# Expert rows padded to 256 and worked off in pairs of tiles, the first layer in rounded halves

## The edit

The padding goes to multiples of 256, and a unit is a pair of tiles of one expert. 17 are always worked off and up to 6 more if the data asks for them; the unused of these come first in the order and are skipped. The first layer takes the weights and the turned rows as two halves each (a rounded value and the rest) of type float32r, and runs hi x hi + lo x hi + hi x lo with 256 columns moving; ScalarE and VectorE make the halves. ScalarE now normalizes the rows. A unit has two gathers and two scatters of 128 rows. The kernel has no other kind of unit. The sorting sequence on VectorE has other steps: after the slots it works out a key of each token and each tile and compares these (46 tiles x 32 instead of 40 x 32). TensorE's filling products ahead of the expert stage go from 16 to 4, and GpSimd waits for the scatter indices before its first gather.

```diff
-TILES = TOKENS // P + E - 1
-AHEAD = 8
+PMIN = TOKENS // (2 * P)
+NP = PMIN + E - 1
+OPT = NP - PMIN
+UNITS = NP
+TPAD = 2 * NP
+AHEAD = 4
 NQ = 4
...
+            def gather(u):
+
+                loaded, count = rows_loaded(u)
+                each = 16 * len(tiles_of(u))
+                if count > each:
+                    pool.wait_ge(loaded, count - each)
+                for t in tiles_of(u):
+                    pool.indirect_dma_start(rows[:, t, :], None, x1_rows,
+                                            bass.IndirectOffsetOnAxis(gather_at[:, t:t + 1], 0)).then_inc(loaded, 16)
+
+            def scatter(u):
+                pool.wait_ge(v_y, u + 1)
+                landed = g_outopt[u] if u < OPT else g_out
+                for t in tiles_of(u):
+                    pool.indirect_dma_start(out, bass.IndirectOffsetOnAxis(scatter_at[:, t:t + 1], 0), rows[:, t, 0:D], None,
+                                            bounds_check=TOKENS - 1, oob_is_err=False).then_inc(landed, 16)
+
+            def landed(u):
+                pool.wait_ge(g_outopt[u], 32)
+
+            used = load_units(pool)
+            pool.wait_ge(v_gat, 1)
+            pool.wait_ge(s_rows, 16 * NG)
+            pool.wait_ge(v_sca, 1)
+            for u in range(NP):
+                where_used(pool, used, u, gather, None)
+                where_used(pool, used, u - AHEAD, scatter, None)
+            for u in range(NP - AHEAD, NP):
+                scatter(u)
+                if u == NP - 1:
+                    for v in range(OPT):
+                        where_used(pool, used, v, landed, None)
+            pool.wait_ge(g_out, 32 * PMIN)
 
         @block.scalar
...
+            def scale_rows(u):
+
+                odd = u % 2
+                act.wait_ge(*rows_loaded(u))
+                if u >= 2:
+                    act.wait_ge(p_ht, u - 1)
+                for i, t in enumerate(tiles_of(u)):
+                    row = rows[:, t, :]
+                    last = act.activation(hg[:, odd, i, :], row[:, 0:D], ACT.Identity, bias=row[:, SHIFT:SHIFT + 1], scale=row[:, RSTD:RSTD + 1])
+                last.then_inc(a_hg, 1)
+            def weights_hi(u):
+
+                act.wait_ge(*expert_loaded(u))
+                if u >= NH:
+                    act.wait_ge(p_gate, banks_before(u - NH + 1))
+                act.activation(whi[:, u % NH, :], wexp[:, u % NW, :], ACT.Copy).then_inc(a_whi, 1)
...
+                act.sem_inc(a_sa, 1)
+
+            for k in range(-2, UNITS):
+                where_used(act, used, k, silu(0), no_silu)
+                if k + 2 < NP:
+                    where_used(act, used, k + 2, weights_hi, no_hi)
+                if k < NP:
+                    where_used(act, used, k, silu(1), no_silu)
+                where_used(act, used, k + 1, copy_input, no_input)
+                where_used(act, used, k + 2, scale_rows, no_scale)
...
+            def gate(i):
+                def part(u):
+                    odd = u % 2
+                    dve.wait_ge(p_gate, 2 * u + i + 1)
+                    dve.wait_ge(a_sa, 2 * u + i + 1)
+                    if u >= 2:
+                        dve.wait_ge(p_y, u - 1)
+                    dve.tensor_tensor(u_all[:, odd, i * F:(i + 1) * F], ps_gate[i][:, :], sa[:, i, :], ALU.mult).then_inc(v_u, 1)
+                return part
+
+            u_all = u
+            def input_lo(u):
+
+                odd = u % 2
+                dve.wait_ge(a_ht, u + 1)
+                if u >= 2:
+                    dve.wait_ge(p_gate, banks_before(u - 1))
+                dve.tensor_tensor(htlo[:, odd, :], ps_ht[odd][:, 0:2 * P], hthi[:, odd, :].bitcast(F32), ALU.subtract).then_inc(v_htlo, 1)
+            def weights_lo(u):
+
+                dve.wait_ge(a_whi, u + 1)
+                if u >= NH:
+                    dve.wait_ge(p_gate, banks_before(u - NH + 1))
+                dve.tensor_tensor(wlo[:, u % NH, :], wexp[:, u % NW, :], whi[:, u % NH, :].bitcast(F32), ALU.subtract).then_inc(v_wlo, 1)
+            def result(u):
+
+                dve.wait_ge(p_y, u + 1)
+                for i, t in enumerate(tiles_of(u)):
+                    row = rows[:, t, :]
+                    last = dve.scalar_tensor_tensor(row[:, 0:D], ps_y[u % 2][:, i * D:(i + 1) * D], row[:, PROB:PROB + 1], row[:, 0:D],
+                                                    ALU.mult, ALU.add)
+                last.then_inc(v_y, 1)
...
+            for k in range(-2, UNITS + 2):
+                where_used(dve, used, k - 2, result, no_result)
+                where_used(dve, used, k, gate(0), no_gate)
+                if k < NP:
+                    where_used(dve, used, k, gate(1), no_gate)
+                if k + 1 < NP:
+                    where_used(dve, used, k + 1, input_lo, no_input_lo)
+                if k + 2 < NP:
+                    where_used(dve, used, k + 2, weights_lo, no_lo)
...
-            keep_clock(16, bank[3])
-            pe.wait_ge(v_te, 1)
+            keep_clock(4, bank[3])
+            used = load_units(pe)
...
+            def turn_input(u):
+
+                pe.wait_ge(a_hg, u + 1)
+                if u >= 2:
+                    pe.wait_ge(v_htlo, u - 1)
+                for i in range(len(tiles_of(u))):
+                    last = pe.transpose(ps_ht[u % 2][:, i * P:(i + 1) * P], hg[:, u % 2, i, :], ident)
+                last.then_inc(p_ht, 1)
+            def first_layer(n):
+                odd = n % 2
+                pe.wait_ge(v_htlo, n + 1)
+                pe.wait_ge(v_wlo, n + 1)
+                hi, lo = whi[:, n % NH, :], wlo[:, n % NH, :]
+                for i in range(2):
+                    if n >= 1:
+                        pe.wait_ge(v_u, 2 * (n - 1) + i + 1)
+                    for ps, c0, full in ((ps_a[i], 2 * i, p_a), (ps_gate[i], FC + 2 * i, p_gate)):
+                        for c in range(2):
+                            cols = slice((c0 + c) * P, (c0 + c + 1) * P)
+                            to = ps[:, c * 2 * P:(c + 1) * 2 * P]
+                            pe.matmul(to, hi[:, cols], hthi[:, odd, :], start=True, stop=False)
+                            pe.matmul(to, lo[:, cols], hthi[:, odd, :], start=False, stop=False)
+                            last = pe.matmul(to, hi[:, cols], htlo[:, odd, :], start=False, stop=True)
+                        last.then_inc(full, 1)
+
+            def no_first(n):
+                keep_clock(1, bank[3])
+                pe.sem_inc(p_a, 2)
+                pe.sem_inc(p_gate, 2)
+
+            def second_layer(n):
+                odd = n % 2
+                e = pe.value_load(unit_expert[0:1, n:n + 1], min_val=0, max_val=E - 1)
+                pe.wait_ge(v_u, banks_before(n + 1))
+                if n >= 2:
+                    pe.wait_ge(v_y, n - 1)
+                width = P * len(tiles_of(n))
+                for i in range(len(tiles_of(n))):
+                    for c in range(FC):
+                        last = pe.matmul(ps_y[odd][:, i * D:(i + 1) * D], u[:, odd, c * width + i * P:c * width + (i + 1) * P],
+                                         w2s[:, bass.ds(e * (FC * D) + c * D, D)], start=(c == 0), stop=(c == FC - 1))
                 last.then_inc(p_y, 1)
 
...
+            def no_second(n):
+                pe.sem_inc(p_y, 1)
+
+            for k in range(-1, UNITS + 1):
+                where_used(pe, used, k, first_layer, no_first)
+                where_used(pe, used, k + 1, turn_input, no_turn)
+                where_used(pe, used, k - 1, second_layer, no_second)
```

More of the change, by code:

```diff
@@ L66 @@
 C_ONE = C_EM + E
-C_ALL = C_ONE + E
+C_THR = C_ONE + E
+C_BASE = C_THR + NP
+C_ALL = C_BASE + 2 * NP
 def constants():
@@ L146, in build @@
         lsum = sb("lsum", [P, B], F32, early)
-        emin = sb("emin", [P, B], F32, early)
         early.close()
         pre = sb("pre", [P, E, B])
[L152 to L155, removed]
         tok = sb("tok", [P, E])
+        quot = sb("quot", [P, E])
+        units = sb("units", [P, E])
+        uend = sb("uend", [P, E])
+        keyd = sb("keyd", [P, E])
+        ucmp = sb("ucmp", [P, NP, E])
+        ukey = sb("ukey", [P, NP, E])
+        ksum = sb("ksum", [P, NP])
+        usum = sb("usum", [P, NP])
+        tkey = sb("tkey", [P, TPAD], BF16)
         sl1 = sb("sl1", [P, E, B])
-        sl2 = sb("sl2", [P, E, B])
         sl3 = sb("sl3", [P, E, B])
@@ L171, in build @@
         bmat = sb("bmat", [P, P, B], BF16)
-        rows = sb("rows", [P, TILES, ROW])
-        hg = sb("hg", [P, 2, D])
-        ht = sb("ht", [P, 2, P])
+        rows = sb("rows", [P, TPAD, ROW])
+        hg = sb("hg", [P, 2, 2, D])
+        hthi = sb("hthi", [P, 2, 2 * P], F32R)
+        htlo = sb("htlo", [P, 2, 2 * P], F32R)
+        whi = sb("whi", [P, NH, 2 * F], F32R)
+        wlo = sb("wlo", [P, NH, 2 * F], F32R)
         sa = sb("sa", [P, 2, F])
-        u = sb("u", [P, 2, F])
+        u = sb("u", [P, 2, 2 * F])
         banks = keep.enter_context(nc.psum_tensor("banks", [P, 8 * 512], F32))
@@ L194, in build @@
```

(177 more changed lines are left out.)

119 lines of the change are left out of this document (55 added, 64 removed).

## The program it belongs to

```python
x = x + attention(ctx, ctx, layernorm(x), mask, W_merge, b_merge)      # 32 x 128 x 128
h = layernorm(x).reshape(-1, 128)
route = softmax(h @ router_w + router_b, axis=1)                       # 8 experts
for e in range(8):
    a, g = split(h @ w1[e], 2, axis=1)                                 # w1[e]: 128 x 1024
    y = silu(a) * g @ w2[e]                                            # w2[e]: 512 x 128
    out = where(argmax(route) == e, y, out)
x = x + out * max(route)
```

## The kernel as it stood

| what | value |
| --- | --- |
| time, median of three runs | 179.7 us (179.54 to 179.99) |
| the profiled execution | 181.08 us, span of the trace 178.9 us |
| granted TensorE clock, 85 to 170 us | 1.00 of full speed |
| busy 100 to 140 us | PE 100%, GpSimd 72%, DVE 51%, ACT 31% |
| tiles: gathers and scatters on GpSimd | 34 and 34, mean 974 and 1005 ns busy |
| first-layer rows of TensorE | 544 (16 for each tile) |
| index products end | 71.8 us |
| first gather starts | 72.79 us |
| first first-layer product starts | 77.87 us |
| last second-layer product ends, last scatter starts | 172.54 us, 175.04 us |
| VectorE from the end of the counts' scan to the tile compare | 61.07 to 64.30 us |
| VectorE gate, 128x512 / ScalarE silu, 128x512 | 692 / 597 ns |

### Profiler output for the unedited kernel

The page is one execution under the profiler, slowest core; times in us unless marked ns, Lnnn a source line. Parts: engine busy times, 40 slices in busy tenths (PEclk is TensorE's granted clock), DMA queues, the critical chain, the costliest instruction groups (busy, mean ns, idle before and its releaser), DMA issues.

```text
span 178.9 us, 4029 instructions
## 1 busy us (share of the span) xinstructions
PE 158.4 (89%) x1208; PEld 141.7 (79%) x1208; DVE 100.1 (56%) x368; ACT 63.4 (35%) x176; POOL 95.0 (53%) x114
## 2 busy tenths in 40 slices
PE   0894998888899569989999999999999999999980
PEld 0684997776573329359999999999999999999970
DVE  1286599988867895125545445454454544634430
ACT  2236988775510042014232332323323223233210
POOL 0335627775435000576776777767776677542432
PEclk9999699999999996599999999999999999999998
DMA  5999999823030500775756767567676676754001
GB/s 163 263 302 299 321 380 429 375 114 118 9 121 0 221 22 5 268 277 178 275 195 253 242 211 283 199 234 258 202 283 205 230 256 203 281 225 176 28 19 32
DMA packets 12217, 36.49 MB, mean 204 GB/s; under 512 B 2613, under 2 KB 3008, under 8 KB 11553
## 3 DMA queue, kind: packets, MB, share of 16 engines
q1 hardware_dynamic: 10018, 31.80, 47.3%
q0 software_dynamic: 2176, 4.40, 10.3%
HBM read 14.10 MB, written 4.39 MB: 103 GB/s over the span
## 4 chain that ended last, share of the span: by engine, by line
PE 64%; DVE 14%; issue 5%; ACT 5%; DMA 4%; SPq 4%; POOL 2%; DVEq 0%; ACTq 0%; POOLq 0%
PE banks L910 34%; PE banks L921 16%; ACT prob L424 4%; DMA xs<-in_x 4%; PE banks L834 4%; DVE bn L532 3%; PE banks L879 3%; PE banks L892 2%; PE banks L812 2%; PE banks L825 2%; DVE x L537 1%; DVE banks L503 1%; DVE bn L482 1%; POOL out_rows L365 1%; POOL att L341 1%
## 5 line engine op out<-in xcount | busy, mean ns | idle before, releaser
L910 PE MATMUL banks<-ht,wexp 128*128 128x128 f32 x544 | 66.4, 275 | 0.6 <-ACT ht L462 0.6
L910 PEld LDWEIGHTS banks<-ht,wexp 128*128 128x128 f32 x544 | 63.4, 192 | 1.0 <-issue 1.0
L365 POOL DMA_INDIRECT out_rows<-rows,scatter_at x34 | 34.2, 1005 | 25.9 <-issue 13.4
L358 POOL DMA_INDIRECT rows<-x_rows,gather_at x34 | 33.1, 974 | 25.2 <-DVE gather_at L735 15.2
L756 DVE TENSOR_TENSOR u<-banks,sa 128x512 f32<-128x512 f32 x34 | 23.5, 692 | 40.1 <-PE banks L910 39.1
L921 PE MATMUL banks<-w2s,u 128*128 x272 | 36.0, 275 | 0.2 <-issue 0.2
L921 PEld LDWEIGHTS banks<-w2s,u 128*128 128x128 f32 x272 | 33.1, 192 | 0.4 <-issue 0.4
L467 ACT ACTIVATE sa<-banks 128x512 f32<-128x512 f32 x34 | 20.3, 597 | 21.8 <-PE banks L910 21.8
L462 ACT ACTIVATE ht<-banks 128x128 f32<-128x128 f32 x34 | 9.4, 277 | 52.0 <-PE banks L892 52.0
L834 PE MATMUL banks<-numbers 128*128 128x512 bf16 x78 | 19.6, 406 | 0.0
L749 DVE TENSOR_SCALAR hg<-rows 128x128 f32<-128x128 f32 x34 | 14.2, 418 | 6.7 <-DMA rows<-x_rows,gather_at 6.0
(11 more groups left out here) (93 smaller groups left out, 160.1 us busy)
## 6 DMA issues: line engine op xcount, KB each, us to landing
wexp<-w1s SPq DMA_DIRECT2D x34, 512.0 KB, 3.5
w1s<-in_w SPq DMA_DIRECT2D x4, 1024.0 KB, 15.0
x_rows<-x SPq DMA_DIRECT2D x8, 264.0 KB, 2.3
xs<-in_x SPq DMA_DIRECT2D x8, 256.0 KB, 7.5
w2s<-in_w SPq DMA_DIRECT2D x1, 2048.0 KB, 23.3
ctxt<-in_ctx_t SPq DMA_DIRECT2D x4, 308.0 KB, 7.3
ctxk<-in_ctx_k SPq DMA_DIRECT2D x4, 308.0 KB
rows<-x_rows,gather_at POOLq DMA_INDIRECT x34, 2.9
```

The lines of the kernel that those rows point to most:

```text
L358: pool.indirect_dma_start(rows[:, i, :], None, x1_rows, bass.IndirectOffsetOnAxis(gather_at[:, i:i + 1], 0)).then_inc(g_rows[i % NQ], 16)
L365: pool.indirect_dma_start(out, bass.IndirectOffsetOnAxis(scatter_at[:, i:i + 1], 0), rows[:, i, 0:D], None, bounds_check=TOKENS - 1, oob_i ...
L910: last = pe.matmul(ps[:, c % FC * P:(c % FC + 1) * P], wexp[:, k % NW, c * P:(c + 1) * P], ht[:, odd, :], start=True, stop=True)
```

## Measured

New time over old: 1.097, so slower.

The changed kernel took 197.39 us (median of four, 196.56 to 198.79), the kernel before on the same chip 179.84 us. The ratio is 1.097, with an interval of 1.088 to 1.106. The profiled execution took 196.56 us, its span is 194.8 us, where before it was 178.9 us (an execution of 181.08 us).

The account below looks back on a forecast made before the run. GpSimd's transfers were to become the bound: first result at about 89.4 us, 66 transfers at 1.31 us to 175.9, then 2.9 us, a span of 178.8 us; predicted time 179.6 us, range 173.5 to 186.

Parts of the forecast that it names:

- TensorE's share: Expert stage, TensorE: first layer, second layer and turning take 4.69 us a unit, 89 us for 19 units.
- 19 units: Padding to pairs of tiles: four of eight experts with an odd tile count, so 19 units likeliest, 76 transfers against 68.
- The time of a transfer: Expert stage, GpSimd: each gather or scatter takes 1.31 us, four a unit 5.25 us, more than TensorE's 4.69.
- The first scatter: Start of the expert stage: ten gathers end at 87.1 us and the first pair's result is there at about 89.4.
- The first gather: Start of the expert stage: longer sorting (1.3 us) and the scatter-index wait (0.4) move it from 72.8 to 74.5 us.
- The end: End of the expert stage: GpSimd's transfers follow each other at 1.31 us until 175.9 us, with no waits counted.
- The 66 transfers: GpSimd's transfers after the first ten gathers: at 1.31 us each they end at 175.9 us.
- The end behind the last transfer: After the last scatter: the same 2.9 us as before follow, giving a span of 178.8 us.
- the step from span to time: Whole kernel: a span of 178.8 us was turned into a predicted time of 179.6 us.
- 20 units: Strongest way to slower: six experts with an odd tile count, 184.9 us.

## Looking back

### Why the prediction was wrong

The kernel was forecast to take as long as before, 179.6 us with 173.5 to 186 as range; it took 197.4 us. The main cause of the loss is GpSimd's queue of indirect DMAs: padding to pairs makes 76 of them out of 68, and each unit's four need more time than TensorE's share of the unit. With one scatter of each unit left out (half of the results are not written then) and nothing else changed, the time fell from 197.4 to 184.0 us, and TensorE was busy without a gap. The prediction named this bound, and TensorE's share below it. What failed in its sum are three terms: when the first scatter starts, what a transfer costs, and the assumption that the queue is full to the end.

- **19 units** were forecast as the likeliest number, and 38 gathers confirm it. The padding cost was not underestimated by count.
- **TensorE's share** of a unit was put at 4.69 us; it is 4.87 us. A rounded product with 256 columns takes 0.12 us, not 0.11. This step holds, and it costs little here since GpSimd is the bound.
- **The time of a transfer** was put at 1.31 us start to start, 5.25 us a unit. This step failed: a unit took 5.78 us ((173.53 - 98.41) / 13). The plain transfers are as forecast, 1.0 us and 0.30 us between. But a transfer that begins while VectorE subtracts the 128x1024 high halves from the weights (1.22 us) ended 0.8 to 0.9 us behind the end of that, and took up to 2.0 us. The prediction had only added VectorE's busy time (3.5 us a unit, which was right) and did not ask whom it holds up. With the subtraction cut to 8 columns the long transfers went, a unit took 5.20 us and the time was 190.8 us, 6.6 us less.
- **The first scatter** was put at 89.4 us; it came at 95.78. The prediction gave no steps behind its number; the trace shows these. The first gather was 0.7 us later than forecast. From it to the first product of the first layer it took 7.6 us (75.17 to 82.76), where the kernel before took 5.1 (72.79 to 77.87): ScalarE makes the first unit's high halves ahead of normalizing its rows, and waits for these weights until 79.15 us. The first layer then took 5.1 us instead of 2.7, as TensorE ran at half clock behind its pause (granted clock 0.50, 1.00 from 88 us on); with 36 filling products ahead instead of four the clock fell to 0.50 there too, and the first scatter came no earlier. 1.1 us of copies lie between the first two units with nothing to cover them. Vector and GpSimd steps up to the scatter's start took the rest. GpSimd stood still for 7 us meanwhile, since it gathers five units and then waits.
- **The end** was put as a full queue up to the last scatter. This failed too: the last gather ended at 175.8 us, but the last result came 13 us later, at 189.3. In between lie the landing of the rows, their normalizing and turning, one unit's first layer and three units' second layers, as TensorE does the second layer of a unit only behind the turning of the rows two units on. GpSimd waited 4 us for these results. That the order is what costs them is read from the trace; no run changed it.
- With seven units gathered ahead instead of four the pauses at the start and the end vanished, 11 us, and the time was 191.1 us: 6.3 us less, since the transfers' busy time grew by 5 us: more of them began near the subtraction's start and took nearly 2 us.

From the forecast start of the first scatter (89.4) to the measured one are 6.4 us. The 66 transfers from there were to take 86.5 us and took 97.3 (95.78 to 193.11), 10.8 us more, of which the rows show 7.9 us as lengthened transfers and 4 us as waits at the end, less about 1 us as the plain ones ran a little faster than put. The end behind the last transfer was 1.2 us shorter. 6.4 + 10.8 - 1.2 = 16.0 us are the distance between the forecast span of 178.8 us and the measured 194.8 us. The forecast time lies 17.8 us off. The rest comes from the step from span to time: the prediction added 0.8 us, the distance of before's median from the span of another, slower execution, while the profiled executions themselves took 2.2 us (before) and 1.8 us (after) more than their spans. With 2.2 us its own sum gives 181.0 us.

Against before, the loss does not need the halves. With pairs of tiles but a plain float32 first layer, and all else of the change kept, the kernel took 198.6 us, and its interval overlaps that of the change. TensorE bounds it then: 19 units at 5.46 us are 103.7 us against 94.9 us for 34 tiles at 2.79 us, so the padding costs 8.9 us of the 19.4 us lost there. Its first layer also starts 6.3 us later than before (84.13 against 77.87 us), and its first unit takes 5.73 us instead of 3.46. How much of this later start the pairs cause, and how much the longer sorting and the fewer filling products, no run separates. The halves save TensorE 0.6 us a unit, and GpSimd's queue, slowed by the making of these very halves, takes it back.

The range was too narrow because it held only the number of units: no transfer longer than 1.31 us and no error of the pipeline's start and end. The way to slower that it named, 20 units, did not happen.

### What to carry to other kernels

When an engine with no slack becomes the bound, price its queue with everything that runs beside it: here a VectorE subtraction with both inputs in SBUF stretched the indirect DMAs that GpSimd started meanwhile, and cutting it to 8 columns saved 6.6 us. When work gets larger units, price also the first unit and the last: a deeper lead of gathers filled 11 us of pauses here and saved 6.3 us. A saving of an engine is worth only its distance to the next bound; here 0.6 us of 5.46 us a unit on TensorE met a queue that took 5.78 us.

### What the runs showed of the hardware that was not expected

- An indirect DMA on GpSimd that starts inside a 1.22 us VectorE subtraction of two SBUF inputs ends 0.82 to 0.90 us behind its end (15 cases in the changed kernel's trace, among them the starts at 103.01, 114.07, 136.55 and 153.12 us); one that had started before it is not lengthened. With seven units gathered ahead, two scatters began only 0.02 to 0.03 us behind the subtraction's start (98.42 and 166.75 us): they kept 1.0 us, and the subtraction took 1.27 to 1.28 us.
- With 36 filling products, at full clock from 76 us on, and then 2.9 us nearly without work, the granted clock was still 1.00 when the first layer began, and fell to 0.50 within a microsecond of its start, while TensorE was busy. In the same execution it fell to 0.50 again at about 161 us, when TensorE was at work again behind a pause of 1.3 us. In both cases a pause lay before the fall; that it is the cause was not tested.
- A float32r pass of 256 columns takes 0.12 us at full clock and 0.21 us at half; a float32 row with 128 columns takes 1.79 / 16 = 0.11 us at full clock.
